# The third layer's attention: natural scores spread evenly over the steps, row maxima turned in the context bank, eight exponential buffers, a value sum for empty rows

## What was changed

In the third layer the natural scores become one stream over all heads: two stand in each step, six ahead of the first step (`LEAD`), and the rest follow without regard to the head. The value products of a pair of steps are issued one pair later, the exponentials have eight buffers instead of four, and the contexts of the heads move to other tiles (`ctx2`). The maxima are reduced as negated minima, so one operation less combines them, and they are turned as bf16 in the head's own context bank. ScalarE copies that row after the sixth exponential of a head instead of after the seventh, and the context after the fifth instead of the second. Empty rows are no longer blocked in the natural scores; a sum of the values over all nodes is computed per batch (eight products ahead of the natural scores), multiplied by the empty flags and added to the context. The first layer's scores are scaled so that the clip runs from -1 to 1 against `nlim_t`, and its exponential scales back; the second layer's steps compare with `nlim_t`. The declarations of tiles and signals are left out below.

```diff
-AHEAD = [3, 3, 3, 3, 2, 2, 0, 0]
+LEAD = 6
...
-        ctx2 = maps[:, 4:8, :].rearrange("p t (s n) -> p (t s) n", n=HALF)
+        late2 = parts[:, :, :, :].rearrange("p a b n -> p (a b n)").bitcast(F32).rearrange("p (s n) -> p s n", n=HALF)
+
+        def ctx2(h):
+
+            if h >= 5:
+                return late2[:, h - 5, :]
+            return (hT, hT, flat(bufd[:, :, :]), flat(bufd[:, :, :]), flat(bufc[:, :, :]))[h][
+                :, (h % 2) * HALF:(h % 2 + 1) * HALF]
...
+                gp.wait_ge(csum2_out.sem, csum2_out.at(b, 1))
+                lone2_ready.by(gp.tensor_tensor(
+                    lone[:, :, :], empty[:, :].unsqueeze(2).broadcast_to([P, NT, H1 * F1]),
+                    csum[:, :].unsqueeze(1).broadcast_to([P, NT, H1 * F1]), ALU.mult))
...
-                    p0_ready.by(act.activation(maps[:, n % 8, :], maps[:, n % 8, :], ACT.Exp))
+                    p0_ready.by(act.activation(maps[:, n % 8, :], maps[:, n % 8, :], ACT.Exp, scale=-CLIP))
...
+                act.wait_ge(csum2_ps.sem, csum2_ps.at(b, 1))
+                csum2_out.by(act.copy(csum[:, :].rearrange("p (h f) -> p h f", f=F1),
+                                      ps[:, 5, 0:H1 * 32].rearrange("p (h f) -> p h f", f=32)[:, :, 0:F1]))
...
                 for h in range(H1):
                     def max_row(h):
                         act.wait_ge(mrow_ps.sem, mrow_ps.at(b, h + 1))
-                        mrow_ready.by(act.copy(stq[K2:K2 + 1, h, :].rearrange("p (a n) -> p a n", a=2),
-                                               ps[K2:K2 + 1, 6:8, :]))
+                        mrow_ready.by(act.copy(stq[K2:K2 + 1, h, :], ps[K2:K2 + 1, 4 + h % 2, :].bitcast(BF16)))
 
                     if h == 0:
                         max_row(0)
                     for jt in range(NT):
                         n = h * NT + jt
                         act.wait_ge(s2_ready.sem, s2_ready.at(b, n + 1))
-                        if n >= 4:
-                            act.wait_ge(pv2.sem, pv2.at(b, (n - 4) // 2 + 1))
-                        p2_ready.by(act.activation(maps[:, n % 4, :].rearrange("p (a n) -> p a n", a=2),
+                        if n >= 8:
+                            act.wait_ge(pv2.sem, pv2.at(b, (n - 8) // 2 + 1))
+                        p2_ready.by(act.activation(maps[:, n % 8, :].rearrange("p (a n) -> p a n", a=2),
                                                    ps[:, 2 * (n % 2):2 * (n % 2) + 2, :], ACT.Exp))
-                        if jt == 1 and h > 0:
+                        if jt == 4 and h > 0:
                             act.wait_ge(pv2.sem, pv2.at(b, NT // 2 * h))
-                            ctx2_out.by(act.copy(ctx2[:, h - 1, :], ps[:, 4 + (h - 1) % 2, :]))
-                        if jt == NT - 2 and h + 1 < H1:
+                            ctx2_out.by(act.copy(ctx2(h - 1), ps[:, 4 + (h - 1) % 2, :]))
+                        if jt == 5 and h + 1 < H1:
                             max_row(h + 1)
                 act.wait_ge(pv2.sem, pv2.at(b, NT // 2 * H1))
-                ctx2_out.by(act.copy(ctx2[:, H1 - 1, :], ps[:, 4 + (H1 - 1) % 2, :]))
+                ctx2_out.by(act.copy(ctx2(H1 - 1), ps[:, 4 + (H1 - 1) % 2, :]))
...
-            seq(ve.tensor_scalar(block_n[:, :, :], nat01[:, :, :], -1.0, BIG, ALU.add, ALU.mult))
+            seq(ve.tensor_scalar(rden[:, NT:2 * NT], empty[:, :], -BIG, BIG, ALU.mult, ALU.add))
+            for it in range(NT):
+                seq(ve.tensor_scalar(block_n[:, it, :], nat01[:, it, :], -1.0, rden[:, NT + it:NT + it + 1], ALU.add,
+                                     ALU.mult))
...
-                                                           block_t[:, jt, :], ALU.is_gt))
+                                                           nlim_t[:, jt, :], ALU.is_gt))
...
-                            -CLIP, limit_t[:, c, half * HALF:(half + 1) * HALF].unsqueeze(1).broadcast_to([P, 2, HALF]),
-                            ALU.max, ALU.min))
+                            1.0, nlim_t[:, c, half * HALF:(half + 1) * HALF].unsqueeze(1).broadcast_to([P, 2, HALF]),
+                            ALU.min, ALU.max))
...
-                    if n >= 3:
-                        ve.wait_ge(nat_used.sem, nat_used.at(b, n - 2))
                     carry(ve)
                     nat_used.by(ve.tensor_tensor_reduce(
                         junk[:, n % 3, :], ps[:, 6 + n % 2, :], block_n[:, it, half * HALF:(half + 1) * HALF],
-                        1.0, -3.0e38, ALU.add, ALU.max, msplit[:, h % 2, it, half:half + 1]))
+                        -1.0, 3.0e38, ALU.add, ALU.min, msplit[:, h % 2, it, half:half + 1]))
 
                 def minus_max(h):
                     ve.wait_ge(nat_used.sem, nat_used.at(b, (h + 1) * 2 * NT))
                     if h >= 2:
                         ve.wait_ge(mrow_ps.sem, mrow_ps.at(b, h - 1))
-                    link(ve.tensor_tensor(mtop[:, h % 2, :], msplit[:, h % 2, :, 0], msplit[:, h % 2, :, 1],
-                                          ALU.max))
-                    mneg_ready.by(ve.tensor_scalar(mneg[:, h % 2, :], mtop[:, h % 2, :], -1.0, None, ALU.mult))
+                    mneg_ready.by(ve.tensor_tensor(mneg[:, h % 2, :], msplit[:, h % 2, :, 0], msplit[:, h % 2, :, 1],
+                                                   ALU.min))
...
-                    ctx2_nat.by(ins)
+                    reduced = mark(ins)
+                    if q == 0:
+                        ve.wait_ge(lone2_ready.sem, lone2_ready.at(b, 1))
+                    after(reduced)
+                    both = slice(2 * q, 2 * q + 2)
+                    ctx2_nat.by(ve.tensor_tensor(gsum[:, :, both, :], gsum[:, :, both, :],
+                                                 lone[:, :, :].rearrange("p t (h f) -> p t h f", f=F1)[:, :, both, :],
+                                                 ALU.add))
...
                 for a in range(2 * NT):
                     row_max(0, a)
                 minus_max(0)
-                for h in range(H1):
-                    a = 0
-                    for jt in range(NT):
-                        if h + 1 < H1:
-                            for _ in range(AHEAD[jt]):
-                                row_max(h + 1, a)
-                                a += 1
-                            if AHEAD[jt] and a == 2 * NT:
-                                minus_max(h + 1)
-                        if h == H1 - 1 and jt % 2 and jt < NT - 1:
-                            context(jt // 2)
+                for a in range(LEAD):
+                    row_max(1, a)
+                for n in range(H1 * NT):
+                    for k in (2 * NT + LEAD + 2 * n, 2 * NT + LEAD + 2 * n + 1):
+                        if k < H1 * 2 * NT:
+                            row_max(k // (2 * NT), k % (2 * NT))
+                            if k % (2 * NT) == 2 * NT - 1:
+                                minus_max(k // (2 * NT))
+                    if n // NT == H1 - 1 and n % 2 and n % NT < NT - 1:
+                        context(n % NT // 2)
...
-                        if h:
-                            pe.wait_ge(mrow_ready.sem, mrow_ready.at(b, h))
...
                 def max_row(h):
 
                     pe.wait_ge(mneg_ready.sem, mneg_ready.at(b, h + 1))
+                    if h >= 2:
+                        pe.wait_ge(ctx2_out.sem, ctx2_out.at(b, h - 1))
+                    row = ps[K2:K2 + 1, 4 + h % 2, :].bitcast(BF16)
                     for it in range(NT):
-                        ins = pe.matmul(ps[K2:K2 + 1, 6 + it // 4, (it % 4) * P:(it % 4 + 1) * P],
-                                        mneg[:, h % 2, it:it + 1], ident_b[:, :], start=True, stop=True)
+                        ins = pe.transpose(row[:, it * P:(it + 1) * P], mneg[:, h % 2, it:it + 1], ident_b[:, :])
                     mrow_ps.by(ins)
...
+                    if m == 4:
+                        pe.wait_ge(csum2_out.sem, csum2_out.at(b, 1))
                     if m % 4 == 0 and h >= 2:
                         pe.wait_ge(ctx2_out.sem, ctx2_out.at(b, h - 1))
                     for odd in range(2):
                         for half in range(2):
                             c = 32 * (2 * odd + half)
                             ins = pe.matmul(ps[c:c + 32, 4 + h % 2, :], v2[:, jt + odd, h, :],
-                                            maps[:, (2 * m + odd) % 4, half * HALF:(half + 1) * HALF],
+                                            maps[:, (2 * m + odd) % 8, half * HALF:(half + 1) * HALF],
...
-                for a in range(2 * NT):
-                    natural_scores(0, a)
-                max_row(0)
-                scores2(0, 0)
-                scores2(0, 1)
...
-                for h in range(H1):
-                    a = 0
-                    for jt in range(NT):
-                        n = h * NT + jt
-                        left = AHEAD[jt] if h + 1 < H1 else 0
-                        for half in range(2):
-                            if left > half:
```

(83 more changed lines are left out.)

## The program it belongs to

```python
q, k, v = jnp.split(jnp.einsum('fnc,ck->fnk', x, w_qkv), 3, axis=-1)   # 8 heads of 16
scores = jnp.einsum('fnhd,fmhd->fhnm', q, k) / jnp.sqrt(D)
scores = jnp.where((adj > 0)[None, None], scores, -1e9)
attn = jax.nn.softmax(scores, axis=-1)
t = jnp.einsum('fhnm,fmhd->fnhd', attn, v).reshape(F, N, C)
x = _layernorm(x + t, ln1_g, ln1_b)
h = jax.nn.relu(jnp.einsum('fnc,cd->fnd', x, w1) + b1)
x = _layernorm(x + jnp.einsum('fnd,dc->fnc', h, w2) + b2, ln2_g, ln2_b)
```

## The kernel as it stood

| | before |
|---|---|
| time, median of 3 | 3643.09 us |
| profiled execution: its own time / its span | 3644.5 us / 3642.7 us |
| TensorE matmul busy | 2619.6 us (72%) |
| TensorE weight loads busy | 1240.9 us (34%) |
| VectorE busy | 2418.4 us (66%) |
| ScalarE busy | 1664.0 us (46%) |
| GpSimd busy | 793.6 us (22%) |
| natural scores (L1321), x1024 | 424.2 us, 417 ns each |
| transposed scores (L1340), x1024 | 398.4 us, 389 ns each |
| mask on top (L1342), x920 recorded | 355.3 us, 386 ns each |
| value products (L1356), x2048 records | 272.8 us, 605 ns each |
| row maxima (L1003), x1024 | 664.2 us, 686 ns each |
| exponentials (L578), x512 | 522.4 us, 1024 ns each |
| copy of the maxima's row (L568), x64 | 64.3 us, 1004 ns each |

### Profiler output for the unedited kernel

The page is one execution under the profiler, slowest core; times in us unless marked ns, Lnnn a source line. Parts: engine busy times, 40 slices in busy tenths (PEclk is TensorE's granted clock), DMA queues, the critical chain, the costliest instruction groups (busy, mean ns, idle before and its releaser), DMA issues.

```text
span 3642.7 us, 53154 instructions
## 1 busy us (share of the span) xinstructions
PE 2619.6 (72%) x16733; PEld 1240.9 (34%) x16837; DVE 2418.4 (66%) x6917; ACT 1664.0 (46%) x1869; POOL 793.6 (22%) x642
## 2 busy tenths in 40 slices
PE   3667965788757877569786697856967669667695
PEld 1242332423424234242333333333333333424334
DVE  4785567855677656776567765776656766578664
ACT  1453534644446444354443454544544536346352
POOL 1340024300243002330133301332014320143101
PEclk8877988889878898778897798977989779887797
DMA  2001000010000100001000010000000000000100
GB/s 70 7 1 36 1 7 6 1 36 1 7 6 1 36 1 7 6 6 31 1 7 6 11 26 1 7 6 17 20 1 7 7 21 15 1 7 1 28 9 6
DMA packets 47317, 43.19 MB, mean 12 GB/s; under 512 B 14576, under 2 KB 33648, under 8 KB 47024
## 3 DMA queue, kind: packets, MB, share of 16 engines
q1 hardware_dynamic: 47024, 39.57, 4.4%
HBM read 10.03 MB, written 4.19 MB: 4 GB/s over the span
## 4 chain that ended last, share of the span: by engine, by line
issue 55%; PE 18%; DVE 12%; POOL 10%; ACT 4%; POOLq 0%; DVEq 0%; ACTq 0%; another core or an unknown queue 0%
PE ps L1434 4%; DVE maps L908 2%; PE ps L1207 2%; PE ps L1179 2%; PE ps L1169 2%; PE ps L1160 2%; POOL rstd L384 2%; POOL bufd L414 1%; DVE maps L872 1%; PE ps L1271 1%; ACT maps L545 1%; PE ps L1221 1%; POOL arena L439 1%; POOL arena L436 1%; POOL arena L440 1%
## 5 line engine op out<-in xcount | busy, mean ns | idle before, releaser
L1003 DVE CUSTOM_DVE_ANT_0 junk<-ps,block_n 128x512 bf16<-128x512 f32 x1024 | 664.2, 686 | 368.9 <-issue 363.7
L578 ACT ACTIVATE maps<-ps 128x1024 f32<-128x1024 f32 x512 | 522.4, 1024 | 423.9 <-PE ps L1342 389.2
L532 ACT ACTIVATE parts<-maps,sd 128x1024 bf16<-128x1024 f32 x384 | 412.2, 1138 | 209.2 <-DVE maps L872 203.2
L1321 PE MATMUL ps<-arena 96*128 96x512 bf16 x1024 | 424.2, 417 | 109.5 <-DMA arena<-ones_b 78.7
L384 POOL TENSOR_TENSOR rstd<-mv,neg_half 128x4 f32<-128x4 f32 x96 | 95.7, 1011 | 1634.3 <-DVE mv L748 1634.3
L1340 PE MATMUL ps<-arena 97*128 97x512 bf16 x1024 | 398.4, 389 | 22.6 <-ACT arena L568 18.2
L908 DVE SCALAR_TENSOR_TENSOR maps<-ps,limit_t 128x1024 f32<-128x1024 f32 x256 | 301.6, 1220 | 89.0 <-PE ps L1207 87.8
L1342 PE MATMUL ps<-block_t,neg_ident_b 128*128 128x512 bf16 x920 | 355.3, 386 | 0.0
L545 ACT ACTIVATE maps<-maps 128x1024 f32<-128x1024 f32 x256 | 269.9, 1057 | 152.6 <-DVE maps L908 147.6
L1286 PE MATMUL ps<-arena,maps 128*128 128x102 bf16 x4096 | 254.3, 217 | 110.8 <-DVE maps L875 61.5
L872 DVE TENSOR_TENSOR maps<-parts,block_t 128x1024 bf16<-128x1024 bf16 x384 | 305.3, 853 | 15.7 <-ACT parts L532 8.9
(11 more groups left out here) (222 smaller groups left out, 3969.3 us busy)
## 6 DMA issues: line engine op xcount, KB each, us to landing
arena<-parts SPq DMA_DIRECT2D x768, 32.0 KB, 2.0
maps<-in_adj SPq DMA_DIRECT2D x1, 4096.0 KB, 12.9
xin<-in_x SPq DMA_DIRECT2D x8, 512.0 KB, 4.0
out_x<-xr SPq DMA_DIRECT2D x8, 512.0 KB, 3.2
wqkv<-in_L_gnn_w_qkv SPq DMA_DIRECT2D x1, 192.0 KB, 5.1
ffn<-in_L_gnn_w SPq DMA_DIRECT2D x2, 64.0 KB, 3.7
bufd<-in_L_gnn_a SPq DMA_DIRECT2D x1, 128.0 KB, 3.6
brow<-in_L_gnn_ln_g SPq DMA_DIRECT2D x2, 64.0 KB, 5.5
```

Of the source, the lines that this page charges most:

```text
L532: sign_ready.by(act.activation(sign[:, k % 4, :], src, ACT.Sign, bias=sd[:, jt, nh + h:nh + h + 1]))
L578: p2_ready.by(act.activation(maps[:, n % 4, :].rearrange("p (a n) -> p a n", a=2), ps[:, 2 * (n % 2):2 * (n % 2) + 2, :], ACT.Exp))
L1003: nat_used.by(ve.tensor_tensor_reduce(junk[:, n % 3, :], ps[:, 6 + n % 2, :], block_n[:, it, half * HALF:(half + 1) * HALF], 1.0, -3.0e38, ...
L1321: nat_ps.by(pe.matmul(ps[:, 6 + n % 2, :], stq[0:K2, h, it * P:(it + 1) * P], stk[0:K2, h, half * HALF:(half + 1) * HALF], start=True, sto ...
```

## Forecast, written ahead of the run

TensorE was taken to set the pace, at 16.31 us a head. Value sum +32, context addition +4, setup +2, heads -12 and prologue -8 gave +18 us, 3661 us; predicted 3660 us, between 3622 and 3684.

## Measured

The edit hardly moved the run time (+0.26%).

The kernel after the change takes 3650.97 us (median of 10 runs, 3649.49 to 3658.97) where the kernel before took 3642.28 us on the same chip: a ratio of 1.0026 with a 95% interval of 1.0016 to 1.0036, so 0.26% slower. The profiled executions span 3650.1 and 3642.7 us, a difference of 7.4 us.

What follows compares the result with a forecast made beforehand.

Steps and rivals of the forecast that it cites:

- A head wins little: Third layer's heads on TensorE: even order removes one loss, the maxima wait grows; net 0.2 us a head, 12 us won.
- Six natural scores leave the stream for the waits of the prologue: Third layer, ahead of the heads: six natural scores fill TensorE's waits there, winning 1 us a batch, 8 us.
- The sum costs 5.4 us a batch: Behind the ones row's wait: eight f32 products cost about 5.4 us, warming returns perhaps 1.5; net 4 a batch, 32 us.
- The extra addition to the context: Tail of each batch in the third layer: adding to the context costs 0.5 us a batch, 4 us.
- The setup costs 1 or 2 us: Kernel setup: costs 1 or 2 us once, entered in the sum as +2 us.
- The way that was named for the other side: Heads: copy delays nothing, 53 us won; prologue 8 us; sum costs only 27 us: 3610 us. Faster overall had 0.28.

## Review

### Why the prediction was right in its direction and a little too high

The prediction was slower by 18 us (3660 us); measured are 8.7 us (3650.97 us). The main cause of the slowdown is the sum of the values that the change put on TensorE's path: eight f32 products behind the wait for the ones row, 5.5 us in each batch before the first natural score can start. With these products left out the kernel took 3621.8 us, 29 us less and 0.74% faster than the kernel before; with them moved ahead of that wait, into TensorE's idle time, it took 3635.3 us, 0.27% faster. All the rest of the change together wins time, and less than it costs to have the sum there. It wins so little because of a second cause, the new place of ScalarE's copy of the maxima: with that copy alone put back behind the seventh exponential the kernel took 3611.7 us, so undoing either of the two turns the slowdown into a gain.

- *A head wins little, since the copy of the maxima now stands between two exponentials that TensorE's next head needs; about 0.7 us of waiting remains, 0.2 us a head is won.* Right: 0.67 us of waiting, and 16.31 us a head became 16.01. With the copy put back the wait was gone and a head took 15.33 us. The reordering had 0.98 us a head to give and gave 0.30.
- *Six natural scores leave the stream for the waits of the prologue (the part of a batch ahead of the first transposed score), 1 us a batch.* Right in kind: four more natural scores stand there now, and with the sum left out, so that TensorE's granted clock is 0.50 (1.2 GHz) there as it was before, that stretch grew by only 0.13 us (14.51 against 14.38). In the same run everything from the first natural score to the division is 2.66 us a batch shorter than before (147.53 against 150.19), 21 us over eight batches; the prediction had 12 us for the heads and 8 for the prologue. The total agrees better than its parts: 0.30 us for 7 heads and 8 batches are 17 us, which leaves about 4 for the prologue.
- *The sum costs 5.4 us a batch and gives back 1.5 us by a warmer clock, net 32 us.* The cost is right: the first natural score starts 5.44 us later. That it gives something back is right too: the granted clock is at 1.00 (2.4 GHz) for the first 5.3 us of the natural scores, which take 13.77 us instead of 14.51 without the sum. How much it gives back in all is not settled. In the two profiled executions it is 2.27 us (0.74 there and 1.53 up to the division), but the 1.53 us are first heads, which took 14.84 to 18.22 us within the one kernel after the change. The net cost is 23 us by these profiles and 29 us by the medians, with single executions without the sum between 16 and 43 us under the median after the change; the predicted 32 us lie inside.
- *The extra addition to the context costs 0.5 us a batch at the tail, 4 us.* The addition costs what was said where the clock is the same: from the last transposed score to the division 5.64 us became 6.11, with the addition (0.44 us) in between. In four of the eight batches before the change, however, the last turn of the context (its transposition by TensorE) ran at a clock of 0.50 to 0.53 and took 1.9 to 2.0 us instead of 1.09, and the stretch 6.4 to 6.5 us; after the change that turn ran at 1.00 in every batch. So the mean is 6.10 us after 6.05, and the term vanished in the total. The turn of the second and the third batch before, and the turn and the addition of the third batch after:

```profile
896.26 1.09 PE L1377 MATMUL ps<-ident,maps 128*128 128x128 f32 x8 [0.78 <-ACT maps L586]
1341.91 1.95 PE L1377 MATMUL ps<-ident,maps 128*128 128x128 f32 x8 [0.78 <-ACT maps L586]
```

```profile
1349.38 1.09 PE L1395 MATMUL ps<-ident,parts 128*128 128x128 f32 x8 [0.78 <-ACT parts L602]
...
1351.46 0.44 DVE L1045 TENSOR_TENSOR gsum<-gsum,v 128x272 f32<-128x272 f32 x1
```

- *The setup costs 1 or 2 us.* It is 3.4 us.

So in the profiles the terms read +23 (the sum of the values, net) - 19 (the rest of the third layer, 187.89 us a batch before the change and 185.47 without the sum) + 3.4 (setup) = +7.4 us, where +32 + 4 + 2 - 12 - 8 were predicted. The mechanisms were right. That the total came out 9 us lower lies in the sum's net cost and in the tail, and there in where the clock stood in the profiled executions, which the prediction could not know; part of the closeness is luck. The way that was named for the other side, that the copy of the maxima delays nothing and the kernel takes 3610 us, is not what happened, but it is there to be had: with the copy in its old place the kernel took 3611.7 us.

That moving the sum into the idle time gave 15.7 us and not the 36 that its earlier start (4.5 us a batch) promised is the clock, as the rows of that kernel show: the same products take 0.61 to 0.63 us for the first 9.1 us of the heads, at a granted clock of 0.50, and the first head takes 18.17 us in the mean of the batches instead of 15.34.

What stays open: why the clock rises 1.75 us into the heads in one execution and 8.7 or 9.2 us in others; whether the two gains add, since no run had both the sum early and the copy late; and which part of the reordering (the even order, the later value products, the eight buffers) removed the 0.95 us a head, since no run took one of them alone.

### What to carry to other kernels

Work that a reordering brings along belongs where its engine idles, and the place is read from the waits around it: moved from behind a wait to in front of it, the sum here let the next stage start 4.5 us earlier out of the 5.4 it had cost. When one engine does two jobs for another, check in which order the consumer needs the two results that stand next to each other; a copy slipped in ahead of the result that is needed first gave back 0.67 of the 0.95 us that the new order won in each head. And where a stretch starts on a cold clock, allow for some microseconds either way, and look at more than one execution before a difference of that size is put down to the change: first heads of the same program took 14.8 to 18.2 us.

### What the runs showed of the hardware that was not expected

- The moment at which the clock rises differs between executions and between batches, also where the instructions ahead of it are the same. Products that start on a granted clock of 0.50 (1.2 GHz) were at 1.00 after 1.75 us in the third batch after the change, after 9.2 us with the sum moved forward, and after 8.7 us with only the later copy of the maxima put back. Inside one execution it differs too: after the change the first head took 18.22 us in the first batch and 14.84 to 15.00 us in the others, before it 17.04 to 18.29 us.
- 512 columns start 0.43 us apart at the lower clock and 0.22 us apart at the higher. The Trainium skill, page "TensorE: Matmul & The Clock Gate", section Part 1, gives 426.7 and 215.7 ns for them, and the trace agrees. The same section says that the number of cold products at the start differs between runs of one kernel; here the first heads differ between executions (14.97 and 17.88 us in the third batch of two that share their program up to there) and also between batches of one.
- In the profiled executions of the three experiments the spans lie within 1.4 us (3633.6, 3632.3 and 3633.3 us), although their third layers differ by up to 1.1 us a batch: what one won in the third layer it lost elsewhere, without the sum 6.6 us against the kernel after the change outside the third layer. Equal spans did not mean equal programs here.
- One kernel varied by 1% with its mean granted clock: seven executions with the copy put back took 3598 to 3635 us, those of about 3634 us at a mean granted clock of 0.836 to 0.838 and those of 3598 and 3605 us at 0.850. With the sum left out it was 3608 us at 0.850 and 3635 us at 0.842.
- ScalarE's copy of one partition of 1024 elements took 1005 ns from bf16 in PSUM and 1004 ns from f32: the narrower type won nothing.
